# A graph network kernel: two blocks of neighbour sums in one sweep, with matmuls of 500 columns

## The edit

In layers 1 and 2 a list of sweeps replaces the list of blocks. A sweep takes two blocks, one in each slot of the ring, with one weight load and one matmul of 500 columns (250 of each slot) into one PSUM bank; in layer 1 the last two blocks, in layer 2 the last one, keep sweeps of their own. The sweep's steps are counted so that other work stays at about the same place in time. A block's load is cut into four quarters, each behind the sweep's passing of that quarter. The means of both blocks are taken after the sweep, from the two parts of the bank, and their products follow in the next sweep, half a sweep apart. Nine sweeps of layer 1 and eleven of layer 2 are double.

```diff
-    HALF = -(-NA // 2)
-    halves = [(0, HALF), (HALF, NA)]
+    quarters = [(NA * k // 4, NA * (k + 1) // 4) for k in range(4)]
+    quarter_from = {a0: k for k, (a0, _) in enumerate(quarters)}
...
+    sweeps = [[], [], []]
+    for layer in (1, 2):
+        D = len(orders[layer])
+        alone = D % 2 or 2 * (layer == 1)
+        sweeps[layer] = [[j, j + 1] for j in range(0, D - alone, 2)] + [[j] for j in range(D - alone, D)]
...
+    def places(layer, u):
+        js = sweeps[layer][u]
+        t0 = NA * (js[0] - 2)
+        if len(js) == 2:
+            return [(t0 + 2 * a + part, a, (part,)) for a in range(NA) for part in range(2)]
+        return [(t0 + a, a, (0, 1)) for a in range(NA)]
...
+    for layer, a0 in ((1, NA // 8), (2, NA // 4)):
         o = orders[layer]
-        dense_lin[layer][a0] = [o[0]]
-        dense_lin[layer][a1] = [o[1]]
-        for j in range(3, len(o)):
-            dense_lin[layer][NA * (j - 2) + a0] = [o[j - 1]]
+        for u, js in enumerate(sweeps[layer][1:]):
+            for k, j in enumerate(sweeps[layer][u]):
+                dense_lin[layer][NA * (js[0] - 2) + a0 + k * (NA if len(js) == 2 else NA // 4)] = [o[j]]
...
+        def agg_banks(layer, u):
+            return ([(3, 4), (5, 6)], [(3,), (4,)])[layer - 1][u % 2]
...
+        def dve_means(layer, u, scale):
+            js = sweeps[layer][u]
+            for j in js:
+                dve_mean(vbase[layer] + j, agg_banks(layer, u), scale, swept(layer, u),
+                         BD * slot_of[layer][orders[layer][j]] if len(js) == 2 else 0)
...
         def block_load(layer, j, k):
             c = orders[layer][j]
-            a0, a1 = halves[k]
-            if k == 0:
-                sp.wait_ge(t_half, vbase[layer] - vbase[1] + j - 1)
+            a0, a1 = quarters[k]
+            u = sweep_of[layer][j - 2]
+            if k < 3:
+                sp.wait_ge(t_part, 3 * (sbase[layer] + u) + k + 1)
             else:
-                sp.wait_ge(t_agg, vbase[layer] + j - 1)
+                sp.wait_ge(t_agg, swept(layer, u))
...
+        def pe_sums(layer, u, view, a, part):
+            r = P if a < FULL else LAST
+            js = sweeps[layer][u]
+            for m, b in enumerate(agg_banks(layer, u)):
+                lhs = view[0:r, a, part, m * P:m * P + P]
+                if len(js) == 2:
+                    ins = pe.matmul(bank[b][:, 0:2 * BD].rearrange("p (s d) -> p s d", s=2), lhs,
+                                    ring[0:r, :, BD * a:BD * a + BD], start=(a, part) == (0, 0), stop=(a, part) == (FULL, 1))
+                else:
+                    ins = pe.matmul(bank[b][:, 0:BD], lhs, blk[slot_of[layer][orders[layer][js[0]]]][0:r, a, :],
+                                    start=(a, part) == (0, 0), stop=(a, part) == (FULL, 1))
+            if part == 1 and a + 1 in quarter_from:
+                ins.then_inc(t_part, 1)
+            elif part == 1 and a == FULL:
+                ins.then_inc(t_agg, 1)
...
+            for u in range(1, len(sweeps[1])):
+                pe.wait_ge(v_mean, vbase[1] + sweeps[1][u - 1][0])
+                for t, a, summed in places(1, u):
+                    if a in quarter_from and summed[0] == 0:
+                        quarter_here(1, u, quarter_from[a])
+                    for part in summed:
+                        pe_sums(1, u, wide, a, part)
                     for b in dense_lin[1].get(t, []):
                         pe_product1(b)
```

More of the change, by code:

```diff
@@ L156, in gnn_program, with swept @@
                     ring_in[layer, c] = 16 * n
+    sweeps = [[], [], []]
[3 more added lines that the diff above has]
+        sweeps[layer] = [[j, j + 1] for j in range(0, D - alone, 2)] + [[j] for j in range(D - alone, D)]
+    sweep_of = [{j: u for u, js in enumerate(k) for j in js} for k in sweeps]
+    sbase = [0, 0, len(sweeps[1])]
+    def swept(layer, u):
+        return NB + sbase[layer] + u + 1
+    def places(layer, u):
[4 more added lines that the diff above has]
+        return [(t0 + a, a, (0, 1)) for a in range(NA)]
     dense_lin = [{}, {}, {}]
-    for layer, a0, a1 in ((1, NA // 8, NA // 4), (2, NA // 4, NA // 2)):
+    for layer, a0 in ((1, NA // 8), (2, NA // 4)):
         o = orders[layer]
-        dense_lin[layer][a0] = [o[0]]
-        dense_lin[layer][a1] = [o[1]]
-        for j in range(3, len(o)):
-            dense_lin[layer][NA * (j - 2) + a0] = [o[j - 1]]
+        for u, js in enumerate(sweeps[layer][1:]):
+            for k, j in enumerate(sweeps[layer][u]):
+                dense_lin[layer][NA * (js[0] - 2) + a0 + k * (NA if len(js) == 2 else NA // 4)] = [o[j]]
     dense_lin[2][NA * (len(orders[2]) - 3) + FULL] = [orders[2][-1]]
@@ L327, in gnn_program @@
         d_store = [sem(f"d_store{s}") for s in range(2)]
-        d_load = [[sem(f"d_load{s}{k}") for k in range(2)] for s in range(2)]
+        d_load = [[sem(f"d_load{s}{k}") for k in range(4)] for s in range(2)]
         d_rcb = [sem(f"d_rcb{s}") for s in range(2)]
@@ L355, in gnn_program @@
             sem(n) for n in ("a_z", "a_std", "a_relu1", "a_hi1", "a_relu2", "a_hi2", "a_log", "a_exp"))
-        t_turn, t_cells, t_agg, t_half, t_lin, t_h0, t_sums, t_isp, t_tot, t_pair, t_quad, t_lin2, t_fin = (
-            sem(n) for n in ("t_turn", "t_cells", "t_agg", "t_half", "t_lin", "t_h0", "t_sums", "t_isp", "t_tot", "t_pair",
+        t_turn, t_cells, t_agg, t_part, t_lin, t_h0, t_sums, t_isp, t_tot, t_pair, t_quad, t_lin2, t_fin = (
+            sem(n) for n in ("t_turn", "t_cells", "t_agg", "t_part", "t_lin", "t_h0", "t_sums", "t_isp", "t_tot", "t_pair",
                              "t_quad", "t_lin2", "t_fin"))
@@ L866, in dve_hot, with dve_mean @@
             ins.then_inc(v_hot, 1)
-        def dve_mean(v, banks, scale):
-            dve.wait_ge(t_agg, v + 1)
+        def dve_mean(v, banks, scale, sums_no, col=0):
+            dve.wait_ge(t_agg, sums_no)
             dve.wait_ge(d_rcb[v % 2], 16 * (v // 2 + 1))
@@ L873, in dve_mean @@
                 ins = dve.scalar_tensor_tensor(agm[:, v % 2, m, :].rearrange("p (g d) -> p g d", d=GD),
-                                               bank[b][:, 0:BD].rearrange("p (d g) -> p g d", d=GD),
+                                               bank[b][:, col:col + BD].rearrange("p (d g) -> p g d", d=GD),
                                                scale if isinstance(scale, float) else scale[:, m:m + 1],
@@ L1052, in dve_layer0 @@
                     if c >= 2 and i == 2:
-                        dve_mean(c - 2, [agg_bank0(c - 2)], 1.0 / S0)
+                        dve_mean(c - 2, [agg_bank0(c - 2)], 1.0 / S0, c - 1)
                     if c >= 2 and i == 11:
@@ L1083, in dve_layer0 @@
                         dve.tensor_copy(isp[:, :], bank[1][:, 0:1]).then_inc(v_isp, 1)
-            dve_mean(NB - 1, [agg_bank0(NB - 1)], 1.0 / S0)
+            dve_mean(NB - 1, [agg_bank0(NB - 1)], 1.0 / S0, NB)
             dve.wait_ge(t_tot, 1)
@@ L1534, in block_load, with quarter_here @@
                          .rearrange("p (a d) -> p a d", d=BD)).then_inc(d_load[slot_of[layer][c]][k], 16)
-        def half_here(layer, c, k):
-            if ring_in[layer, c]:
+        def quarter_here(layer, u, k):
+            for j in sweeps[layer][u]:
+                c = orders[layer][j]
                 pe.wait_ge(d_load[slot_of[layer][c]][k], ring_in[layer, c])
+        def pe_sums(layer, u, view, a, part):
[13 more added lines that the diff above has]
+                ins.then_inc(t_agg, 1)
         def bn_vector(layer, own):
@@ L1631, in sync_layer1 @@
                 table_store(sp, 1, wide, xcuts[k], xcuts[k + 1])
[L1632 to L1641, removed]
+            for u in range(1, len(sweeps[1])):
+                for k in range(4):
+                    for j in sweeps[1][u]:
+                        block_load(1, j, k)
+                for j in sweeps[1][u]:
+                    rcb_load(v + j)
+            sp.wait_ge(t_agg, swept(1, len(sweeps[1]) - 1))
             for a0, a1, r in ((0, FULL, P), (FULL, NA, LAST)):
@@ L1680, in dve_layer1 @@
                 dve_lo(wide, 2, 256, t, a_hi1, v_lo1)
[L1681 to L1685, removed]
+            dve_means(1, 0, bnw[:, 0, 2, :])
+            for u in range(1, len(sweeps[1])):
+                for t in sorted({t for t, _, _ in places(1, u)}):
                     for n in hot_at[1].get(t, []):
@@ L1691, in dve_layer1 @@
                         dve_group_mean(1, n, own)
-                dve_mean(vbase[1] + j, agg_banks1(o1[j]), bnw[:, 0, 2, :])
+                dve_means(1, u, bnw[:, 0, 2, :])
             dve_last_stats(1)
         def pe_layer1():
-            heads = o1[0:2]
             pe.wait_ge(a_z, 2 * NB)
@@ L1706, in pe_layer1 @@
                 pe.wait_ge(v_lo1, pieces_upto(2, t))
[L1707 to L1723, removed]
-                    for part in range(2):
[L1725 to L1730, removed]
+                for a in range(2 * t, min(2 * t + 2, NA)):
+                    for part in range(2):
```

(41 more changed lines are left out.)

## The computation

```python
def _mean_agg(x, src, dst, n):
    msg_sum = jax.ops.segment_sum(x[src], dst, num_segments=n)
    cnt = jax.ops.segment_sum(jnp.ones((src.shape[0], 1), x.dtype), dst, num_segments=n)
    return msg_sum / jnp.maximum(cnt, 1.0)
def _sage_conv(x, src, dst, Wl, bl, Wr):
    return _mean_agg(x, src, dst, x.shape[0]) @ Wl.T + bl + x @ Wr.T
...
h = _sage_conv(x, src, dst, Wl0, bl0, Wr0)
h = relu(_batch_norm(h, gamma0, beta0))
h = _sage_conv(h, src, dst, Wl1, bl1, Wr1)
h = relu(_batch_norm(h, gamma1, beta1))
h = _sage_conv(h, src, dst, Wl2, bl2, Wr2)
return log_softmax(h, axis=-1)
...
h = maximum(_layernorm(x), 0)
x = x + ref(h, ...)
```

## The kernel as it stood

| | |
|---|---|
| time, median of 3 (lowest to highest) | 1584.37 us (1583.73 to 1584.45) |
| profiled execution, its time / its span | 1584.4 / 1582.6 us |
| mean granted TensorE clock | 0.973 |
| PE busy (matmuls) | 1403.9 us, 89% |
| PEld busy (weight loads, beside PE) | 1125.9 us, 71% |
| POOL busy | 639.2 us, 40% |
| DVE / ACT busy | 559.7 / 541.1 us |
| DMA | 298.02 MB, mean 188 GB/s |

### Its profile

How to read it: one execution, slowest core, us unless ns; L and a number is a source line. 1 busy time by engine, 2 the same in 40 slices (tenths; PEclk the granted TensorE clock), 3 DMA queues, 4 the chain that set the end, 5 groups by cost and what they waited for, 6 DMA issues and landing times. The chain is left out here.

```text
span 1582.6 us, 37175 instructions
## 1 busy us (share of the span) xinstructions
PE 1403.9 (89%) x16601; PEld 1125.9 (71%) x16601; DVE 559.7 (35%) x1023; ACT 541.1 (34%) x906; POOL 639.2 (40%) x636
## 2 busy tenths in 40 slices
PE   1499999999999999888988988988988898999997
PEld 0377777777777788666766766766766886788886
DVE  6968686868777632000010100001000211212223
ACT  4887878787877654000000000000000330000001
POOL 4332222222222000666566566566562004666640
PEclk9999999999999999999999999999999999999998
DMA  5254545454545427555555556455551367898992
GB/s 154 87 187 174 183 176 180 168 183 170 189 165 198 178 55 276 172 169 191 189 171 210 170 171 212 154 170 177 200 167 46 108 234 271 296 327 292 315 315 81
DMA packets 83896, 298.02 MB, mean 188 GB/s; under 512 B 17680, under 2 KB 53026, under 8 KB 70508
## 3 DMA queue, kind: packets, MB, share of 16 engines
q1 hardware_dynamic: 51900, 225.46, 39.8%
q0 software_dynamic: 25408, 65.24, 13.6%
q10 hardware_dynamic: 6424, 4.88, 1.0%
HBM read 204.30 MB, written 91.22 MB: 187 GB/s over the span
## 5 line engine op out<-in xcount | busy, mean ns | idle before, releaser
L1132 PE MATMUL bank<-ring,parts 128*128 128x250 f16 x6664 | 825.7, 274 | 41.3 <-issue 35.1
L1132 PEld LDWEIGHTS bank<-ring,parts 128*128 128x128 f16 x6664 | 624.5, 98 | 154.6 <-issue 65.2
L500 POOL DMA_INDIRECT hots<-table,src_i x518 | 492.9, 951 | 510.0 <-DMA table<-parts 204.1
L636 ACT CAST ring<-cells 128x980 f16<-128x980 f32 (+1 forms) x325 | 335.4, 1058 | 109.6 <-PE cells L1124 97.9
L1132 PE MATMUL cells<-ring,parts 128*128 128x250 f16 x1960 | 241.5, 276 | 27.4 <-issue 26.5
L864 DVE TENSOR_TENSOR hots<-iotas,tab 128x980 f16<-128x980 f16 (+3 forms) x262 | 245.4, 995 | 10.3 <-ACT tab L600 10.3
L1132 PEld LDWEIGHTS cells<-ring,parts 128*128 128x128 f16 x1960 | 190.2, 99 | 71.3 <-issue 49.2
L1669 ACT ACTIVATE Z<-bank,vec 128x250 f32<-128x250 f32 x48 | 20.0, 468 | 432.8 <-PE bank L1150 249.9
L1124 PEld LDWEIGHTS cells<-hots 64*128 64x128 f16 x4670 | 80.4, 96 | 95.6 <-issue 50.4
L1124 PE MATMUL cells<-hots 64*128 64x49 f16 x4670 | 107.2, 186 | 42.5 <-DVE hots L864 34.7
L452 POOL DMA_INDIRECT rows_i<-in_dst_rows_dram,row_i x25 | 36.3, 1453 | 192.4 <-DVE row_i L729 186.6
(11 more groups left out here) (199 smaller groups left out, 845.8 us busy)
## 6 DMA issues: line engine op xcount, KB each, us to landing
c_blocks<-ring SPq DMA_DIRECT2D x25, 3062.5 KB
ring<-c_blocks SPq DMA_DIRECT2D x39, 1562.5 KB
ring<-c_blocks SPq DMA_DIRECT2D x39, 1500.0 KB
rcb<-rc_row SPq DMA_DIRECT2D x68, 125.0 KB
hots<-table,src_i POOLq DMA_INDIRECT x518
Z<-in_x_dram SPq DMA_DIRECT2D x4, 768.0 KB, 7.5
table<-parts SPq DMA_DIRECT2D x2, 1536.0 KB
table<-parts ACTq DMA_DIRECT2D x2, 1536.0 KB
```

What stands on the lines that cost most here:

```text
L500: pool.indirect_dma_start(out=got[layer][:, 5 * (r % NGOT) + i, :], out_offset=None, in_=tables[layer], in_offset=bass.IndirectOffsetOnAxi ...
L636: act.copy(blk[c % 2][:, :, :].rearrange("p a (d g) -> p a d g", d=GD)[:, :, :, GPS * i:GPS * i + n], cells[t % 2][:, :, 0:n * NA].rearran ...
L1132: return pe.matmul(bank[b][:, 0:BD], view[0:r, a, part, m * P:m * P + P], blk[s][0:r, a, :], start=(a, part) == (0, 0), stop=(a, part) == ...
```

## On the chip

New time over old: 0.9684, so faster.

| | before | after |
|---|---|---|
| time, median (lowest to highest) | 1584.15 us (1583.73 to 1584.45) | 1532.87 us (1531.83 to 1537.24) |
| span of the profiled execution | 1582.6 us | 1531.7 us |
| mean granted clock | 0.973 | 0.976 |
| PE busy, instructions | 1403.9 us, 16601 | 1377.2 us, 13759 |
| PEld busy | 1125.9 us | 845.9 us |

The ratio is 0.9684, with an interval from 0.9667 to 0.9701: 51.3 us faster.

A forecast was written before the change was run, and what follows sets the result against it. TensorE was taken to bound both layers. Matmuls 9 us, idle time 35 us and clock 9 us made 53 us, less 4 us for late loads: from 1584 us to 1535 us, between 1503 and 1570.

The forecast's parts named there:

- The clock: Layer 1: granted clock 0.96 against 1.00 where TensorE never pauses, 18 us of 443; half expected back, 9 us.
- The matmuls themselves: Layers 1 and 2: 2842 fewer matmuls at 3 ns each, weight load already hidden, give 9 us.
- The pauses: Layers 1 and 2: TensorE idles 70 us for "issue", as if instructions came too slowly; half expected back, 35 us.
- DMA in layer 2: Late in layer 2 DMA has little left and both blocks must arrive together; 4 us taken off the gain.
- The means behind a double sweep: Mean of two blocks comes in one lump after a sweep; first product about 2.6 us into the next, as before.

## Review

### Why the prediction was right, and where it was not

The main cause of the gain is that TensorE pauses less under the gathers when its sums are fewer and longer instructions. With each matmul of 500 columns split into two of 250 and all else of the change kept, the kernel took 1589.49 us where the kernel before, run beside it on the same chip, took 1592.83, so 2.9 of the 3.2% hang on the long matmuls. With the gathers left out of both kernels only 9.6 us lie between them (1456.84 and 1447.26 us). So some 10 us of the 51 are time saved in each matmul, and some 40 us are time no longer lost to GpSimd's indirect DMAs. Most of that loss is still there: in the profiled executions the gathers cost layers 1 and 2 together 129 us before the change and 88 us after it.

**The time.** 1535 us were predicted and 1532.87 measured; a gain of 49 us was forecast and 51.3 came. That the two lie so close is in part luck. The forecast had 35 us of idle time; in layers 1 and 2 idle time fell by 24 us and busy time by 25. The clock gave less than its term, the refilling after pauses had no term, and the loads cost nothing.

**The matmuls themselves.** I put 9 us on 2842 fewer matmuls at 3 ns, with the weight load hidden. A run of 22 long ones gives 211.9 ns each against 2 x 107.2 ns, 2.5 ns a pair, and without the gathers the two kernels lie 9.6 us apart, 3.4 ns a pair. The term was right.

The Trainium skill, "TensorE: Matmul & The Clock Gate", section "Wait — 56ns, not 53.3ns?", puts a fixed cost of about 2.5 ns on each matmul at the full clock, on top of its columns. By that, an estimate for 2842 matmuls is 7 us; the 2.5 ns a pair of the trace agree, and the 9.6 us between the kernels without gathers lie a little above.

**The pauses.** I expected half of 70 us back, that is, half of the idle time "for issue" of the sums and of the rounds of gathered blocks. The same kinds of wait come to 42.1 us after the change, 28 us less. The size was near, but the reason that I gave missed a step. I wrote that instructions seemed to be supplied too slowly, and did not ask what slowed them. The pauses fall into the time of the gathers: without gathers the waits of the sums "for issue" vanish, and with the same bytes on ScalarE's hardware queue the kernel took 1466.2 us, close to the 1456.84 us without them. That long matmuls suffer less would fit an engine that gets its instructions a few at a time, but no run shows the mechanism, and only 5 of the 106 pauses longer than 0.45 us in layer 1 overlap a packet of the queue that loads instructions.

**The clock.** I expected half of the lost clock back, 9 us. The granted clock of layer 1 is 0.96 before and after, and by the trace's clock records TensorE spent 48.7 us of layer 1 at the lower level before and 44.7 us after, which is worth about 2 us. This step was wrong. The clock came back in full (1.00) only with the gathers gone; why fewer pauses cost nearly as much clock is not shown. What filled part of this place in the sum is the refilling after each pause, which counts as busy time and which I had left out: layer 1's busy time fell by 18.1 us, of which the merged matmuls explain 4, the refilling 7 (44 waits fewer, 0.16 us each) and the clock 2; the other 5 are not explained.

**DMA in layer 2.** I took off 4 us for loads that might come late. In the kernel after, TensorE never waits for a block's load, so the term was not needed. With the blocks loaded by halves in place of quarters and all else of the change kept, such waits came to 5.0 us, and the ratio to the kernel before, 0.9723 (0.9685 to 0.9761), can't be told from that of the change.

**The means behind a double sweep.** I wrote that the first linear product comes 2.6 us into the next sweep, as before, and saw no cost. (The trace of the kernel before has it 3.0 us in where nothing lies between, 828.10 to 831.09 us.) Here a part of the gain was lost. The timeline of the kernel after around one such end (start us, us, engine, line, operation, count, idle before):

```profile
809.30 1.01 PE L1575 MATMUL bank<-ring,parts 128*128 128x500 f16 x4
...
810.57 2.28 PE L1575 MATMUL bank<-ring,parts 128*128 128x500 f16 x10
...
815.68 0.80 SPq L1559 DMA_DIRECT2D ring<-c_blocks  x2
815.69 1.63 DVE L891 SCALAR_TENSOR_TENSOR agm<-cells,bnw,rcb 128x250 f32<-128x250 f32 x4 [13.92 <-remote]
816.67 1.32 PEld L1172 LDWEIGHTS bank<-Z,wr 128*128 128x128 f32 x4 [4.30 <-issue]
816.70 1.99 PE L1172 MATMUL bank<-Z,wr 128*128 128x250 f32 x4 [3.85 <-issue]
```

The same place in the kernel after without gathers:

```profile
781.99 1.01 PE L1572 MATMUL bank<-ring,parts 128*128 128x500 f16 x4
782.18 0.79 SPq L1556 DMA_DIRECT2D ring<-c_blocks  x2
782.19 1.63 DVE L888 SCALAR_TENSOR_TENSOR agm<-cells,bnw,rcb 128x250 f32<-128x250 f32 x4 [7.72 <-PE cells L1572]
```

In both, the sweep ends in bank "cells" just ahead of the first row, and VectorE's mean and SyncE's next load wait for that. Without gathers both start 0.2 us after that row; with them both start 6.4 us after it, in the same instant, and the product that needs the mean leaves TensorE idle for 3.85 us. The record of the semaphore that both wait for has its update at 815.67 us, 6.6 us after the start of the sweep's last matmul, and 0.4 us after it without gathers. It is not the two means in one lump that come late, but the signal ahead of them. Waits of this kind come to 4.0 + 3.2 = 7.2 us in the kernel after, 0.7 us in the kernel before, and nothing without gathers.

### What to carry to other kernels

Before idle time "for issue" is put down to an engine's own instructions, lay it beside what GpSimd does in the same stretch, and run the kernel once without its indirect DMAs: that run prices them (136 us here, with GpSimd seemingly beside the path). Where they have to stay, give TensorE fewer and longer instructions: here that took back some 40 of the 136 us. Leaving more room between a stage's last matmul and the first one that needs its result from another engine should help too, but was not tried. Merging matmuls for the weight load's sake alone brings little where the load is hidden: 2.5 to 3.4 ns a pair here.

### What the runs showed of the hardware that I had not expected

- GpSimd's indirect DMAs hold up TensorE with no wait between them. Layer 1's sweeps took 628.3 us with them and 514.5 us without, for the same matmuls; with each gather replaced by a load of 128 adjoining rows on ScalarE's hardware queue TensorE was busy 514.09 of 525 us, at a higher DMA share (0.63 against 0.52). The Trainium skill, "DMA: Bandwidth & Descriptors", section "SWDGE vs HWDGE vs iDMA", says that the descriptors of DMAs from GpSimd are computed by its cores and put in SBUF, and those of SP and ACT are made by hardware. These runs show that the two ways of issuing differ in what they cost TensorE; they do not show a descriptor.
- They also hold up its signals. From the start of a sweep's last matmul to the start of the mean that waits for it, more than 1 us passed in 3 of 18 sweeps of layer 1 in the kernel before (9.09 us at the most) and in 6 of 10 in the kernel after (7.28 us at the most). Without gathers it was 0.31 us in all 18 and at most 0.41 us in all 10, and with the rows on the hardware queue 0.31 us in all 18. Whether the pauses and the late signals are one thing is open.
- One gather is busy 0.95 us on GpSimd, and GpSimd was busy only 40% of the span. Neither number tells what the gathers cost: 0.31 us each in layer 1 and 0.10 us in layer 2, whose rows are half as long.
